# A six-layer windowed transformer stack on one core: the next layer's weights loaded in eight pieces per layer, and the rest behind their own last reads

## The edit

The projections' weights of the next layer (1.5 MB) are loaded as eight column blocks of 384 columns (192 KB), one in every step, between the copies `vb1` and `vb2`, all on one semaphore; TensorE's q, k and v stages wait for all eight. The 1.0 MB of other weights stay at the end of a layer's first step, but each transfer now waits for its own last read by the layer before (`wo_filled`, `h_filled`, `y_filled`, `y_read`) and has its own semaphore, and `wo`, `h`, `y`, `hid` and `affine` each wait for their own weights in every unit. `wait_ff`'s exception for a layer's first step is gone. The loops of SyncE, VectorE and ScalarE are peeled by the depth of their order.

```diff
@@ -27,6 +27,7 @@
 
 DEPTH, DH, WIN = 6, 64, 32
 INNER = HEADS * DH
+PIECE = 3 * INNER // BATCH
 QCH = INNER // P
 DIN = int(D * 4 * 2 / 3)
 NJ = 3
@@ -64,23 +65,30 @@
         self.kT = [sb(f"kT{i}", [P, QCH, WIN + P]) for i in range(2)]
         self.va = sb("va", [P, VTILES, 2, HEADS, VA])
         self.vb = sb("vb", [P, VTILES, 2, HEADS, VA])
-        self.S = {n: sem("ws_" + n) for n in ("const_loaded", "const_ready", "w_q", "w_k", "w_v", "qks_loaded", "w_ff",
-                                              "cleared", "mask_loaded", "kept", "fetched")}
-
-    def load_ff(self, sp, io, l):
-        done = self.S["w_ff"]
-        sp.dma_start(self.w_o[:, :, :].rearrange("p c n -> p (c n)"), io["w_o"][l]).then_inc(done, 16)
-        sp.dma_start(self.w_1[:, :, :, :].rearrange("p a j n -> p (a j n)"), io["w_1"][l]).then_inc(done, 16)
-        sp.dma_start(self.w_2[:, :, :], io["w_2"][l].rearrange("(j p) n -> p j n", p=JW)).then_inc(done, 16)
-        sp.dma_start(self.b_1[:, :, :].rearrange("p a j -> p (a j)"), io["b_1"][l]).then_inc(done, 16)
-        sp.dma_start(self.vec[:, :], io["vec"][l]).then_inc(done, 16)
-
-    def load_qkv(self, sp, io, l, half):
-
-        for i, kind in enumerate("qkv"):
-            sp.dma_start(self.w_qkv[:, half, i, :], io["w_qkv"][l][:, i * INNER:(i + 1) * INNER]).then_inc(self.S["w_" + kind], 16)
-            if i == 0:
-                sp.dma_start(self.qks[:, half, :, :].rearrange("p a n -> p (a n)"), io["qk_scale"][l]).then_inc(self.S["qks_loaded"], 16)
+        self.S = {n: sem("ws_" + n) for n in ("const_loaded", "const_ready", "w_qkv", "qks_loaded", "w_o", "w_1", "w_2",
+                                              "w_small", "cleared", "mask_loaded", "kept", "fetched")}
+
+    def load_o(self, sp, io, l):
+        sp.dma_start(self.w_o[:, :, :].rearrange("p c n -> p (c n)"), io["w_o"][l]).then_inc(self.S["w_o"], 16)
+
+    def load_1(self, sp, io, l):
+        sp.dma_start(self.w_1[:, :, :, :].rearrange("p a j n -> p (a j n)"), io["w_1"][l]).then_inc(self.S["w_1"], 16)
+
+    def load_2(self, sp, io, l):
+        sp.dma_start(self.w_2[:, :, :], io["w_2"][l].rearrange("(j p) n -> p j n", p=JW)).then_inc(self.S["w_2"], 16)
+
+    def load_small(self, sp, io, l):
+        sp.dma_start(self.b_1[:, :, :].rearrange("p a j -> p (a j)"), io["b_1"][l]).then_inc(self.S["w_small"], 16)
+        sp.dma_start(self.vec[:, :], io["vec"][l]).then_inc(self.S["w_small"], 16)
+
+    def load_qks(self, sp, io, l, half):
+        sp.dma_start(self.qks[:, half, :, :].rearrange("p a n -> p (a n)"), io["qk_scale"][l]).then_inc(self.S["qks_loaded"], 16)
+
+    def load_qkv(self, sp, io, l, half, piece):
+
+        columns = bass.ds(piece * PIECE, PIECE)
+        sp.dma_start(self.w_qkv[:, half, :, :].rearrange("p b n -> p (b n)")[:, columns],
+                     io["w_qkv"][l][:, columns]).then_inc(self.S["w_qkv"], 16)
 
     def kept(self):
 
@@ -119,9 +127,14 @@
             sp.dma_start(bo[:, :], io["bo_rows"]).then_inc(loaded, 16)
 
             sp.dma_start(mask32[:, :, :], io["mask"]).then_inc(early.S["mask_loaded"], 16)
-            early.load_qkv(sp, io, 0, 0)
+            for piece in range(BATCH):
+                early.load_qkv(sp, io, 0, 0, piece)
+            early.load_qks(sp, io, 0, 0)
             sp.dma_start(early.rot[:, :, :, :], io["rot"]).then_inc(early.S["const_loaded"], 16)
-            early.load_ff(sp, io, 0)
+            early.load_o(sp, io, 0)
+            early.load_1(sp, io, 0)
+            early.load_2(sp, io, 0)
+            early.load_small(sp, io, 0)
 
         @block.gpsimd
         def _(pool):
@@ -599,7 +612,7 @@
 POOL_ORDER = stages(
     "fold1- add_q1- add_k1- add_q2- fold2- add_k2- fold3- add_q3- add_k3- fold0 add_k0 add_q0 ")
 SP_ORDER = stages(
-    "vb0 vb1 vb2 vb3 ")
+    "vb0 vb1 weights vb2 vb3 ")
 
 
 SLOTS_OF = (
@@ -621,8 +634,8 @@
 EVENTS.update({kind + "_filled": ("pe", n) for kind, (n, _) in FILLS.items()})
 EVENTS.update({kind + "_read": (engine, n) for kind, (n, engine) in FILLS.items()})
 SLOT = {(kind, n): k for k, names in enumerate(SLOTS_OF) for kind, n, _ in stages(names)}
-PROJECTIONS = [(kind, n) for kind, n, _ in PE_ORDER if kind in ("q", "k", "v")]
-ROTATIONS = [(kind, n) for kind, n, _ in DVE_ORDER if kind.startswith("rotate")]
+PROJECTIONS = [(kind, n) for kind, n, _ in sorted((x for x in PE_ORDER if x[0] in ("q", "k", "v")), key=lambda x: x[2])]
+FIRST_ROTATION = next((kind, n) for kind, n, _ in DVE_ORDER if kind.startswith("rotate") and n == 0)
 VTILES = 3
 FETCH = 256
 RUN = 4
@@ -687,7 +700,7 @@
         S.update(early.S)
         vb_ready = [sem(f"ws_vb_ready{t}") for t in range(TPB)]
         VB_DMAS = [3] + [4] * (TPB - 1)
-        W_FF = 5
+        WEIGHT_DMAS = {"qkv": BATCH, "o": 1, "1": 1, "2": 1, "small": 2}
         CONSTS = 7
         block = ctx.enter_context(nc.Block())
 
@@ -705,11 +718,10 @@
 
             eng.wait_ge(vb_ready[t], 16 * VB_DMAS[t] * (unit + 2))
 
-        def wait_ff(eng, starts, layer):
-
-            if starts is None and layer is not None:
-                eng.wait_ge(S["w_ff"], 16 * W_FF * (layer + 1))
-                passed(eng)
+        def wait_weights(eng, name, unit):
+
+            eng.wait_ge(S["w_" + name], 16 * WEIGHT_DMAS[name] * (unit // BATCH + 1))
+            passed(eng)
 
         def slot(kind, n=0):
             return slots[SLOT[kind, n]]
@@ -719,13 +731,14 @@
 
         def units(eng, order, stage, layer_end=None):
 
+            deepest = max(back for _, _, back in order)
 
             def step(it, l, b, first, looped):
                 starts = l if isinstance(b, int) and b == 0 else None
                 for at, (kind, n, back) in enumerate(order):
                     if looped or 0 <= first - back < DEPTH * BATCH:
 
-                        batch = b if back == 0 or b is None else (BATCH - 1 if starts is not None else b - 1)
+                        batch = None if b is None else (b + BATCH - back) % BATCH
                         before = []
                         if order is PE_ORDER and (kind, n) in SLOT:
                             before = [(k, m, it - ago) for k, m, ago in
@@ -733,43 +746,59 @@
                         stage(kind, n, it - back, batch, before, starts, l)
                 if starts is not None and layer_end:
                     layer_end(it, l)
-            step(0, 0, 0, 0, False)
             if order is PE_ORDER:
-                for first in range(1, RUN):
-                    step(first, 0, None, first, True)
+                for first in range(RUN):
+                    step(first, 0, None, first, False)
 
                 eng.addr_align(FETCH)
                 with eng.Fori(1, DEPTH * BATCH // RUN) as i:
                     for s in range(RUN):
                         step(RUN * i + s, (RUN * i + s) // BATCH, None, RUN + s, True)
             else:
-                with eng.Fori(1, BATCH) as b:
-                    step(b, 0, b, 1, True)
+                for first in range(max(deepest, 1)):
+                    step(first, 0, first, first, False)
+                with eng.Fori(max(deepest, 1), BATCH) as b:
+                    step(b, 0, b, deepest, True)
                 with eng.Fori(1, DEPTH) as l:
                     step(l * BATCH, l, 0, BATCH, True)
                     with eng.Fori(1, BATCH) as b:
                         step(l * BATCH + b, l, b, BATCH + 1, True)
-            step(DEPTH * BATCH, None, BATCH, DEPTH * BATCH, False)
+            for late in range(deepest):
+                step(DEPTH * BATCH + late, None, late, DEPTH * BATCH + late, False)
 
         @block.sync
         def _(sp):
             for t in range(TPB):
                 sp.sem_inc(vb_ready[t], 16 * VB_DMAS[t])
+            def next_weights(unit, batch, starts, layer):
+
+                ahead = (layer + 1) % DEPTH
+                if starts is not None:
+                    for kind in "qkv":
+                        wait(sp, kind + "_filled", unit, 0)
+                        passed(sp)
+                    sp.wait_ge(S["tables"], layer + 1)
+                    passed(sp)
+                    early.load_qks(sp, io, ahead, (layer + 1) % 2)
+                early.load_qkv(sp, io, ahead, (layer + 1) % 2, batch)
+
             def layer_end(it, l):
 
-                for kind in "qkv":
-                    wait(sp, kind + "_filled", it, 0)
-                    passed(sp)
-                sp.wait_ge(S["tables"], l + 1)
-                passed(sp)
-                early.load_qkv(sp, io, (l + 1) % DEPTH, (l + 1) % 2)
                 if not isinstance(l, int):
-
+                    wait(sp, "wo_filled", it - 1)
+                    early.load_o(sp, io, l)
+                    wait(sp, "h_filled", it - 1, NJ - 1)
+                    early.load_1(sp, io, l)
+                    wait(sp, "y_filled", it - 1)
+                    early.load_2(sp, io, l)
                     wait(sp, "y_read", it - 1)
-                    early.load_ff(sp, io, l)
```

(26 more changed lines are left out.)

## The program it belongs to

```python
def attn_layer(x, Wqkv, qs, ksc, Wo):          # 16 heads of 64, windows of 32 tokens
    q, k, v = jnp.split(x @ Wqkv, 3, -1)       # Wqkv: 128 x 3072
    ...
    q = l2norm(q) * qs; k = l2norm(k) * ksc
    q = q * cos * scale + rotate_half(q) * sin * scale
    k = k * cos * inv + rotate_half(k) * sin * inv
    out = local_attention(q, k, v)             # each window sees itself and the one before
    return out @ Wo                            # Wo: 1024 x 128

def ffn_layer(x, g, bln, W1, b1, W2, b2):
    xn = (x - mu) / jnp.sqrt(var + 1e-05) * g + bln
    a, gate = jnp.split(xn @ W1 + b1, 2, -1)
    return a * jax.nn.gelu(gate, approximate=False) @ W2 + b2

for i in range(6):
    x = attn_layer(shift_tokens(x), Wqkv[i], q_scale[i], k_scale[i], Wo[i]) + x
    x = ffn_layer(shift_tokens(x), ln_g[i], ln_b[i], W1[i], b1[i], W2[i], b2[i]) + x
```

## The kernel as it stood

| what | before |
|---|---|
| time, median of 3 runs | 3822.78 us (3821.67 to 3823.15) |
| span of the profiled execution | 3806.1 us |
| TensorE (PE) busy | 3546.5 us, 93% |
| VectorE (DVE) busy | 3233.6 us, 85% |
| ScalarE (ACT) busy | 2526.1 us, 66% |
| GpSimd (POOL) busy | 1558.0 us, 41% |
| DMA, mean | 34 GB/s; the kernel's own queue 13.4% of 16 engines' span, instructions 0.7% |

### Its profile

How to read it: one execution, slowest core, us unless ns; L and a number is a source line. 1 busy time by engine, 2 the same in 40 slices (tenths; PEclk the granted TensorE clock), 3 DMA queues, 4 the chain that set the end, 5 groups by cost and what they waited for, 6 DMA issues and landing times. The chain is left out here.

```text
span 3806.1 us, 123350 instructions
## 1 busy us (share of the span) xinstructions
PE 3546.5 (93%) x51360; PEld 2001.1 (53%) x51360; DVE 3233.6 (85%) x3696; ACT 2526.1 (66%) x3409; POOL 1558.0 (41%) x926
## 2 busy tenths in 40 slices
PE   5999879899999999999999999999999999999997
PEld 2333245555555555555555555555555555555554
DVE  7999778788888888888888888888888889888895
ACT  4888757667666666666766667667666666666764
POOL 4333144344434444434444434344444434444341
PEclk7999989999999999999999999999999999999999
DMA  2000011111121111121111111111211111211112
GB/s 69 2 1 1 23 44 34 28 27 34 29 61 34 27 34 28 37 58 27 34 28 34 50 38 34 28 29 38 55 34 29 27 40 27 62 29 27 37 30 62
DMA packets 60833, 130.63 MB, mean 34 GB/s; under 512 B 16004, under 2 KB 31880, under 8 KB 60424
## 3 DMA queue, kind: packets, MB, share of 16 engines
q1 hardware_dynamic: 60424, 124.06, 13.4%
HBM read 23.58 MB, written 4.19 MB: 7 GB/s over the span
## 5 line engine op out<-in xcount | busy, mean ns | idle before, releaser
L798 POOL TENSOR_TENSOR half_sq<-sq 128x1024 f32<-128x1024 f32 x192 | 500.9, 2609 | 1541.9 <-ACT sq L933 1531.9
L1072 PE MATMUL slot<-w_qkv,xs 128*128 (+1 forms) x2304 | 1102.7, 608 | 25.6 <-issue 17.3
L803 POOL TENSOR_TENSOR cosq<-cosq,sinq 128x1024 f32<-128x1024 f32 x384 | 902.2, 2366 | 368.7 <-DVE sinq L843 368.7
L933 ACT ACTIVATE sq<-slot 128x1024 f32<-128x1024 f32 x384 | 392.0, 1021 | 405.3 <-PE slot L1072 405.3
L1072 PEld LDWEIGHTS slot<-w_qkv,xs 128*128 128x128 f32 x2304 | 411.2, 192 | 432.2 <-issue 423.5
L841 DVE TENSOR_TENSOR cosq<-slot,table 128x1024 f32<-128x1024 f32 x384 | 467.7, 1218 | 143.4 <-ACT sq L933 133.1
L869 DVE TENSOR_TENSOR qk<-cosq,ry 128x1024 f32<-128x1024 f32 x384 | 517.8, 1359 | 11.6 <-ACT ry L990 9.5
L843 DVE TENSOR_TENSOR sinq<-slot,table 128x1024 f32<-128x1024 f32 x384 | 465.8, 1213 | 0.0
L1023 PEld LDWEIGHTS slot<-ident,qk 128*128 128x128 f32 x3072 | 349.5, 141 | 215.0 <-issue 125.3
L1023 PE MATMUL slot<-ident,qk 128*128 128x128 f32 x3072 | 396.1, 275 | 36.4 <-DVE qk L869 32.2
L1053 PE MATMUL slot<-vb,probT 128*32 128x130 f32 x6144 | 327.7, 280 | 16.9 <-issue 10.6
(11 more groups left out here) (123 smaller groups left out, 4940.6 us busy)
## 6 DMA issues: line engine op xcount, KB each, us to landing
vb<-va SPq DMA_DIRECT2D x720, 130.0 KB, 2.3
w_qkv<-in_w_qkv SPq DMA_DIRECT2D x21, 512.0 KB, 5.3
w_o<-in_w_o SPq DMA_DIRECT2D x6, 512.0 KB
w<-in_w SPq DMA_DIRECT2D x6, 342.0 KB
res<-in_x SPq DMA_DIRECT2D x4, 512.0 KB, 5.3
out<-w_qkv SPq DMA_DIRECT2D x8, 256.0 KB, 3.2
kept<-res SPq DMA_DIRECT2D x1, 1536.0 KB, 6.2
w<-in_w SPq DMA_DIRECT2D x6, 171.0 KB
```

What stands on the lines that cost most here:

```text
L798: nc.gpsimd.tensor_tensor(half_sq[:, :, :], squares[:, :, 0, :], squares[:, :, 1, :], ALU.add).then_inc(S["folded"], 1)
L803: nc.gpsimd.tensor_tensor(cosq[:, side], cosq[:, side], sinq[:, side], ALU.add).then_inc(S["qk"[side] + "_added"], 1)
L933: nc.scalar.activation(sq[:, "qk".index(name)].rearrange("p h d -> p (h d)"), flat(name, n), ACT.Square).then_inc(S[name + "_squared"], 1)
L1072: last = nc.tensor.matmul(slot(kind, n)[:, i, :], xs[:, n * P:(n + 1) * P], w_qkv[:, (0 if layer is None else layer) % 2, "qkv".index(kind ...
```

## Measured

Run time stayed within half a per cent, down by 0.44%.

The kernel after takes 3804.82 us (median of 5 runs, 3800.70 to 3808.93), the one before beside it 3821.67 us (3814.97 to 3823.15): 17 us less, ratio 0.9956 with a 95% interval of 0.9944 to 0.9969. Single executions of one kernel differ by up to 8 us here, so the steps of the traces say where time went better than one span does. What stands around the first and last instruction is thus some 2 us, and the two spans, 7 us apart, understate the gain.

What follows compares the result with a forecast made beforehand. TensorE was taken to bound the six-layer stack, losing time at layer ends. 24 us on the path, less 8 for the remaining burst and 3 for pieces and waits, gave 13 us less: 3810 us, between 3797 and 3823; faster 0.71.

Steps and rivals of the forecast that it cites:

- The place of the loss: At a layer's end, burst of about 2.5 MB: 4.3 us a layer, 24 us on the path with the first layer's end.
- the wait of 2.6 us: TensorE's wait at the first layer's end, where only the projections' 1.5 MB move; counted in full among the 24 us.
- Instructions that come late: At a layer's end, TensorE's wait of 4.6 us that no semaphore ends: its instructions come late behind the burst.
- It grows with the bytes: TensorE's wait at a layer's end grows with the burst: 2.6 us at 1.5 MB, 4.6 us at 2.5 MB.
- The rest of the burst: The other weights' 1.0 MB, still together at a layer's end: about 1.6 us each, 8 us for five, by the two sizes.
- Pieces and new waits: 192 KB pieces behind vb1, 2 us for all of them, and the new semaphore waits, 1 us: 3 us of cost.
- The strongest way to slower: Pieces and longer TensorE code delay instructions in every unit: 0.8 us in each of 48, 38 us, giving 3845 us; slower 0.10.
- The wait of 7.7 us: Longest single TensorE wait before the change, taken as a sign that instructions can be late in every unit.

## Looking back

### Why the prediction was right in size and wrong in two of its terms

**What was measured, and its cause.** The kernel became 17 us faster (ratio 0.9956, interval 0.9944 to 0.9969), where 13 us had been forecast. The cause is shown: the 1.5 MB of projection weights no longer stand, in 4 KB rows, in the burst at a layer's end. With them back there in three transfers and everything else as after, the kernel lost the whole gain and took 1.0017 of the time before. In the trace it is one wait of TensorE for its instructions: 4.6 to 5.1 us before, 1.6 to 2.1 us after, in each of five steps.

**The place of the loss, right.** The prediction priced the burst by the whole step that holds it (72.0 us against 67.7 us), not by the wait alone, and put 24 us on the path with the first layer's end. The steps of the two traces say 20.5 us for the five layers and 3.7 us for the first layer's end, 24.2 us. The wait itself shrank by only some 3 us a layer; the rest of the 4.1 us goes with the granted clock. Before, it was 0.69 from 1100.5 to 1105.5 us, behind the long stop, and 0.66 us went to a group of eight value products; after it was 1.00 and 0.43 us. At the first layer's end the prediction counted all of the wait of 2.6 us, though 1.5 us of it stayed.

**Instructions that come late, right, and seen in the trace.** The prediction took it that TensorE's instructions come late behind the burst. TensorE stops between the 122nd and the 123rd of 128 score products, with no wait of the kernel between them, and stops at the same place of the loop body for 1.6 to 2.1 us with no burst near. In the traces of the eight kernels it stopped 189 times for 1 us or more before a score or value product with nothing but "issue" to end the stop. Each of these stops ended 1.2 to 1.6 us after the end of a block of 16,384 bytes in the instruction queue. What the burst changes is when the block starts, here for five steps of each kernel:

| where the projections' 1.5 MB go out | start of the block, against the start of the stop | wait |
|---|---|---|
| in the burst, three transfers (before) | 2.3 to 2.7 us later | 4.6 to 5.1 us |
| the same, with the rest of the edit | 1.8 to 2.1 us later | 4.1 to 4.3 us |
| in the burst, nine row pieces | 0.7 to 1.2 us later | 3.5 to 4.3 us |
| in the burst, eight column pieces | 0.1 us earlier to 0.3 us later | 2.4 to 3.0 us |
| a piece in every step (after) | 0.6 to 0.7 us earlier | 1.6 to 2.1 us |

The Trainium skill, Runtime: NRT & Kernel Launch, under Instruction fetch mechanics, says that an engine's instructions are refilled in blocks of 16 KiB by a DMA queue of the sequencer's own. The profile agrees, with 393 packets of 6.44 MB in the instruction queue, 16.4 KB each.

**"It grows with the bytes", only part of it.** With the same 2.5 MB in one burst, but the projections in eight column pieces with rows of 1.5 KB, the wait was 2.4 to 3.0 us and the kernel took 0.9971 of the time before: two thirds of the gain with nothing moved away. Nine pieces with rows of 4 KB, issued as slowly, gave 3.5 to 4.3 us and 0.9995. So more than the bytes counts. The length of the rows ahead of the block of instructions is the likely reason, but not shown apart: a row piece also covers 48 or 32 partitions where a column piece covers 128. The Trainium skill, DMA: Bandwidth & Descriptors, under Queues, rings and completion order, says that a DMA engine turns from one queue to the next only at packet boundaries, after several descriptors. Short rows would then let the instructions' queue in sooner. The runs agree in direction, 1.9 us a step; at the first layer's end they don't show it (2.6 and 4.3 us with three transfers, 2.3 us with row pieces, 2.9 us with column pieces, one reading each).

**The rest of the burst, sized at 8 us, cost 0 to 3 us.** This step was wrong. The prediction drew a line through 1.5 MB and 2.5 MB down to 1.0 MB and called all of what it read there a cost. But a wait of 1.6 to 2.1 us stands at this place in every fourth step, burst or not. With the 1.0 MB not reloaded at all, the waits were the same, the five steps took 68.1 us on average against 68.7 us, and the ratio was 0.9949 against 0.9956. The extrapolation should have been held against a step of the same loop place without a burst, which the trace before had.

**Pieces and new waits, sized at 3 us, cost more.** This step was wrong too. The rest of the edit, without the pieces, made the kernel 0.17% slower, 6 us. Without any projection transfer in the stack the ratio was 0.9941 against 0.9956, 6 us, an overlap of intervals that leaves this part unsure. The 41 steps without a burst took 2787 us in all in both traces that have a piece in each step, and 2775 to 2783 us in the six others; chance has a part in it, since 4 of the 12 us by which the kernel after exceeds the one before stand in the six steps at the waiting place, where the clock fell three times after and once before. The two errors, 5 to 8 us too much for the burst and some 9 us too little here, have opposite signs. That the forecast of 13 us lay near the 17 us is in part luck. The measured terms don't close either: 24 less 0 to 3 less 12 gives 9 to 12 us, where the interval of the ratio says 12 to 21 us.

**The strongest way to slower**, instructions late in every step, 38 us, did not come: the 41 steps without a burst grew by 12 us in all in the profiled pair, 0.3 us each, and the steps at the one place of the loop body without stops of 1 us for instructions stayed at 66.9 us. The wait of 7.7 us, taken as the sign of it, stands once in each of the eight traces, at 739 to 752 us, before the first product of the four-step loop body, whatever the transfers do.

**What did not count.** Spreading over eight steps was not needed. Three transfers of 512 KB, issued at once where TensorE runs large products, gave 0.9955, the same as the change. The trace shows why in a step without a wait: the 1.5 MB moved from 1071.8 to 1079.9 us, and TensorE's blocks of instructions started at 1071.0 and at 1080.5 us. Where 128 small products pass in 1.5 us, two blocks started 4.4 us apart (1097.70 and 1102.14 us, before). That it pays to stay away from such a stretch was tried with this one other place alone.

### What to carry to other kernels

When TensorE stops in the middle of a run of products that no semaphore guards, look at what the DMA queues move just then, and at whether the same place stops in other rounds of the loop: the first is the burst's part, the second is the floor, 1.6 to 2.1 us here, that none of these kernels took away. The trace may show the transfers of the instructions themselves: compare when a block starts and ends with when the engine goes on. Put bulk loads beside large products, not beside many small ones; if they must stand there, column pieces with short rows hurt less. Price a burst by the length of its whole step against that of a step at the same loop place, since the clock lost behind a long stop comes on top of the stop.

### What the runs showed of the hardware that had not been expected

- After a block of instructions had landed, TensorE took another 1.2 to 1.6 us to go on, in 189 of 189 stops; the block itself took 0.9 to 1.5 us.
- The same 2.5 MB ahead of TensorE's instructions held it for 4.1 to 5.1 us with the projections in three transfers, 3.5 to 4.3 us with nine row pieces (both with rows of 4 KB), and 2.4 to 3.0 us with column pieces in rows of 1.5 KB.
- 1.5 MB in 4 KB rows, moved while large products ran, caused no wait over 0.6 us in four of six cases.
- Stops of TensorE of 1.6 to 2.1 us cost nothing beyond themselves in some steps (67.5 to 67.8 us) and some 2 us more in others (69.5 to 70.1 us). The granted clock parts the two. After the change it was 0.67 behind a stop in a step of 69.8 us, and 1.00 behind one in a step of 67.6 us:

```profile
1370.50:1375.50 5.00, 4.83 (x50) 2.68 (x54) 4.19 (x5) 0.11 (x1) 1.78 (x1) 0.67 0.01 3
1915.50:1920.50 5.00, 5.00 (x77) 3.35 (x78) 4.82 (x6) 1.03 (x2) 1.82 (x1) 1.00 0.01 3
```

Leaving out the first step and the one with the wait of 7.7 us, in the eight traces all 36 steps of 69.3 us and more had a stretch at the lower level, 1.2 GHz, and none of the 324 steps up to 69.1 us had one. Why it came behind one stop of 2.1 us and not behind another is open.
